# The order of the softmax steps within an attention slot, on three engines

### Which function is being tuned?

```python
# attention: 4 query heads of 128, one key/value head, 128 context rows
xn = rmsnorm(layernorm(x), scale)
q  = rope(einsum(xn, q_w)) * 128 ** -0.5
k, v = rope(kv[0]), kv[1]                       # from the context
probs = softmax(where(mask, q @ k.T, MASK_FILL))
x = x + tanh(g_xattn) * einsum(probs @ v, out_w)
# feed-forward, inner width 1536; weights in blocks of 32 at 4 bits
h = act_qdq(layernorm(x))                       # one scale for the whole tensor
up, gate = act_qdq(h @ w_up.T), act_qdq(h @ w_gate.T)
gate = act_qdq(gate * sigmoid_qdq(gate))
x = x + tanh(g_ffn) * (act_qdq(gate * up) @ w_down.T)
```

### Which lines change?

Four things move within a slot; no instruction is added or taken away. VectorE takes the row maxima of a tile at the end of the slot before, where its scores are already ordered by then, and otherwise after the maximum of deviations (`furthest`). ScalarE takes the exponentials ahead of `norm_row`, and the high half of the probabilities ahead of `values_high` and `deviations`. GpSimd takes the gate weight product first, and normalises the probabilities ahead of `row_low`. The square-root table load stays behind the last exponentials.

```diff
@@ VectorE
+            for t in softmax_at(0):
+                row_max(t)
             x_rows(3 * TPC, 4 * TPC)
 
             for m in range(TILES):
-                for t in softmax_at(m):
-                    row_max(t)
                 if m > 1:
                     furthest(m - 2)
+                for t in softmax_at(m):
+                    if not scored_by(t, m - 1):
+                        row_max(t)
                 if m > 0:
                     residual(m - 1)
                 if m + HEAD_AHEAD < TILES:
                     rope(m + HEAD_AHEAD)
                 for t in softmax_at(m):
                     row_inverse(t)
+                for t in softmax_at(m + 1):
+                    if scored_by(t, m):
+                        row_max(t)
                 if m < NH:
                     values_low(1, m)
@@ ScalarE
             for m in range(TILES):
+                for t in softmax_at(m):
+                    exps(t)
+                if TILES - 1 in softmax_at(m):
+                    nc.scalar.activation(ca, ident[:, 0:BATCH], ACT.Sqrt)
                 if m + ROW_AHEAD < TILES:
                     if m % TPC == 0:
                         act.wait_ge(steps, marks[f"row{m + ROW_AHEAD}"])
                     norm_row(m + ROW_AHEAD)
                 for t in softmax_at(m):
-                    exps(t)
-                if TILES - 1 in softmax_at(m):
-                    nc.scalar.activation(ca, ident[:, 0:BATCH], ACT.Sqrt)
+                    probs_high(t)
                 if m < NH:
                     values_high(1, m)
                 if m > 0:
@@
-                for t in softmax_at(m):
-                    probs_high(t)
                 if gate_turn(m, 3):
                     gate_high(*gate_turn(m, 3))
@@ GpSimd
             for m in range(TILES):
+                if gate_turn(m, 3):
+                    gate_value(*gate_turn(m, 3))
+                for t in softmax_at(m):
+                    normalise(t)
                 if m + ROW_AHEAD < TILES:
                     row_low(m + ROW_AHEAD)
-                for t in softmax_at(m):
-                    normalise(t)
                 if gate_turn(m, 4):
                     gate_low(*gate_turn(m, 4))
-                if gate_turn(m, 3):
-                    gate_value(*gate_turn(m, 3))
                 for t in softmax_at(m):
                     probs_low(t)
@@
+def scored_by(t, m):
+    return t <= 2 or (m >= 0 and any(t in scores_at(i) for i in range(m + 1)))
```

### Where does the old version spend its time?

How to read it: one execution, slowest core, us unless ns; L and a number is a source line. 1 busy time by engine, 2 the same in 40 slices (tenths; PEclk the granted TensorE clock), 3 DMA queues, 4 the chain that set the end, 5 groups by cost and what they waited for, 6 DMA issues and landing times.

```text
span 1126.6 us, 15707 instructions
## 1 busy us (share of the span) xinstructions
PE 1014.0 (90%) x4979; PEld 500.4 (44%) x4979; DVE 867.3 (77%) x1413; ACT 602.9 (54%) x993; POOL 140.5 (12%) x132
## 2 busy tenths in 40 slices
PE   3999899998999999999999999997002999999998
PEld 2555566564744444444444444443000444444443
DVE  6997887745778899877688899999899944455551
ACT  4667776655323233233899996766899222121220
POOL 1356566562000000000000000000000000000000
PEclk9999999999999999999999999999556999999999
DMA  9966977657476556678988862243995555444440
GB/s 281 316 121 152 219 186 161 154 138 174 152 206 195 155 171 189 192 251 238 258 292 305 293 228 112 104 156 124 248 370 190 187 187 187 156 167 158 144 157 37
DMA packets 197602, 217.26 MB, mean 193 GB/s; under 512 B 141234, under 2 KB 150706, under 8 KB 195378
## 3 DMA queue, kind: packets, MB, share of 16 engines
q1 hardware_dynamic: 196736, 216.57, 63.6%
q10 hardware_dynamic: 818, 0.13, 0.1%
HBM read 106.56 MB, written 76.55 MB: 163 GB/s over the span
## 4 chain that ended last, share of the span: by engine, by line
PE 82%; issue 9%; DVE 4%; DMA 2%; ACT 2%; POOL 1%; SPq 0%; ACTq 0%; POOLq 0%; DVEq 0%
PE bank L1318 42%; PE bank L1392 19%; PE bank L1236 6%; PE bank L1265 5%; PE bank L1411 3%; PE bank L1253 2%; PE bank L1251 2%; PE bank L1333 1%; DMA arena<-arena 1%; POOL arena L1448 1%; ACT arena L1007 1%; DMA arena<-in_L_xattn_rms_scale 1%; PE bank L1206 0%; PE bank L1248 0%; PE bank L1221 0%
## 5 line engine op out<-in xcount | busy, mean ns | idle before, releaser
L1318 PE MATMUL bank<-arena 128*128 (+1 forms) x2232 | 481.9, 379 | 0.0
L1318 PEld LDWEIGHTS bank<-arena 128*128 128x128 f16 x2232 | 218.4, 98 | 263.1
L1392 PE MATMUL bank<-arena 128*128 128x512 f16 x1008 | 217.7, 379 | 0.0
L1117 ACT ACTIVATE arena<-bank,arena 128x512 f32<-128x512 f32 x180 | 125.1, 706 | 149.1 <-PE bank L1318 110.2
L1392 PEld LDWEIGHTS bank<-arena 128*128 128x128 f16 x1008 | 98.6, 98 | 118.9
L1182 ACT ACTIVATE arena<-arena 128x1024 int16<-128x1024 f32 x42 | 48.3, 1151 | 161.6 <-DMA arena<-up_scratch 134.6
L902 DVE SCALAR_TENSOR_TENSOR arena<-arena 128x1024 int16<-128x1024 int16 x47 | 60.1, 1280 | 74.9 <-ACT arena L1182 74.6
L1236 PE MATMUL bank<-arena 128*128 128x512 f16 x384 | 89.3, 384 | 3.9 <-DVE arena L537 2.8
L1201 PE MATMUL bank<-arena 128*128 128x512 f16 (+1 forms) x67 | 17.5, 416 | 82.6 <-DVE arena L866 82.6
L1265 PE MATMUL bank<-arena 128*128 128x512 f16 x384 | 89.3, 384 | 2.5 <-DMA arena<-arena 2.5
L1432 POOL PARTITION_ALL_REDUCE arena<-arena x6 | 3.6, 596 | 602.5 <-DVE arena L748 258.3
(11 more groups left out here) (206 smaller groups left out, 1289.4 us busy)
## 6 DMA issues: line engine op xcount, KB each, us to landing
arena<-up_scratch SPq DMA_DIRECT2D x84, 512.0 KB, 5.0
gate_scratch<-arena SPq DMA_DIRECT2D x48, 512.0 KB, 3.8
arena<-gate_scratch SPq DMA_DIRECT2D x48, 512.0 KB, 5.0
up_scratch<-arena SPq DMA_DIRECT2D x48, 512.0 KB, 3.7
h_scratch<-arena SPq DMA_DIRECT2D x8, 1024.0 KB, 5.1
arena<-h_scratch SPq DMA_DIRECT2D x8, 1024.0 KB, 4.9
arena<-in_x SPq DMA_DIRECT2D x7, 1024.0 KB, 10.6
out<-arena SPq DMA_DIRECT2D x7, 1024.0 KB, 4.4
```

The source lines that it names most:

```text
L1117: nc.scalar.activation(STG[:, k % 3, o % 2, :], banks[o % MM][:, :], ACT.Copy, scale=(u_undo if up else g_undo)[:, o:o + 1]).then_inc(stg_ ...
L1318: last = nc.tensor.matmul(banks[o % MM][:, :], W[:, W_AT[o], a, k, :], XT[:, cx, x_part, k, :], start=i == 0, stop=i == 3 * KD - 1)
L1392: last = nc.tensor.matmul(banks[par * TPC + tt][:, :], part[:, par, o, tt * P:(tt + 1) * P], WD[:, o // KD, :, a, o % KD, :], start=i == 0 ...
```

### How fast was the old version?

| what | value |
|---|---|
| median of three runs | 1127.28 us |
| the profiled execution: its own time, its span | 1128.42 us, 1126.6 us |
| busy in the span: TensorE, VectorE, ScalarE, GpSimd | 90%, 77%, 54%, 12% |
| mean granted TensorE clock | 0.959 of full speed |
| attention stage | 0 to about 275 us |
| 80 to 120 us: TensorE, VectorE, ScalarE, GpSimd busy | 40.00, 32.57, 28.45, 25.34 us |
| 160 to 200 us: the same | 40.00, 31.80, 30.31, 24.28 us |
| a slot of TensorE between 130 and 240 us, from the chain of waits | 7.18 us, twelve query matmuls in 2.59 us of it |
| ScalarE's deviations of one tile (L1023, L1026) | 0.73, 0.63 and 0.19 us |

### Did it help?

Run time stayed within half a per cent, up by 0.33%.

| | kernel before | changed kernel |
|---|---|---|
| median of 20 runs each, taken side by side | 1124.76 us | 1128.45 us |
| ratio, 95% interval | | 1.0033 [1.0021, 1.0046] |
| the profiled execution: its own time, its span | 1128.42 us, 1126.6 us | 1125.86 us, 1124.1 us |
| mean granted TensorE clock of that execution | 0.959 | 0.962 |

The changed kernel is slower by 0.33%, 3.7 us. The two profiled executions stand the other way round: that of before took 3.7 us more than its kernel's median, that of after 2.6 us less. So their spans can't be subtracted. Behind the last output product of the attention, where the change touches almost nothing, they took 853.1 and 851.2 us; up to its end they took 273.5 and 272.9 us. What can be compared is who waits for whom.

What follows compares the result with a forecast made beforehand. The prediction took TensorE to set the attention's pace. From 1127.3 us it took off 3.5 us at TensorE's wait near 124 us and added 2.5 us at the tail: 1126.3 us, between 1121.5 and 1131.

Steps and rivals of the forecast that it cites:

- TensorE sets the pace and time moves only where it waits: Attention stage: TensorE busy all 40.00 us from 160 to 200 us; time can move only at 123.5 us and at the end.
- VectorE's waits for exponentials would go: Before 123.5 us: VectorE twice waited 3.08 us for late exponentials; most of the 6.2 us was expected to go.
- TensorE's wait of 2.83 us near 124 us was for VectorE's rope: At 123.5 us: TensorE was said to wait 2.83 us because VectorE's rope came late, after its waits for exponentials.
- 3.5 us would be gained there: At 123.5 us: 3.5 us of gain, after VectorE's new waits of about 0.7 us a slot for deviations.
- 4.6 us were there to be had: At 123.5 us: 2.83 us of wait, plus twelve matmuls in 4.42 us against 2.59 us elsewhere, 4.6 us in all.
- The tail: Last attention tiles: ScalarE's step between exponentials grows from 3.6 to 5.1 us; last transposing DMA and product 2.5 us later.
- The rival named in the prediction: Attention: ScalarE's loop reaches 6.6 us, rope stays late, 4.6 us stall stays, tail adds 2.5 to 4: 1131 us; slower, 0.23.

### Why was the prediction wrong?

The main cause of the measured outcome is one of the moves alone: the high half of the probabilities placed ahead of `values_high` and `deviations` on ScalarE. That instruction needs a row that VectorE has to invert and GpSimd to normalise just before. Before, 1.55 us of deviations filled this wait; now ScalarE stood idle, 56.7 us in 29 waits instead of 15.1 us in 18, with work behind it that VectorE wanted. With only this move undone the kernel took 1121.79 us, 0.9974 [0.9956, 0.9992] of the kernel before; with it, 1128.45 us, 1.0033 [1.0021, 1.0046]. The moves that are left (exponentials first, maxima sooner, weight product first) thus gained about 0.26%, 2.9 us, and this one took some 6.6 us (0.59 points of 1124.8 us). The two times were not taken side by side, but their intervals are far apart.

The wait costs more than its length because each engine takes its work in order: no instruction of ScalarE's slot ran ahead of the waiting one in any trace here. The Trainium skill, on the page "Perfetto Trace Analysis", section "Tensor Engine Instruction (MATMUL, LD_WEIGHTS)", says the same, that ACT, DVE and GPSIMD are strict FIFO.

The lateness reaches TensorE through SyncE's queue. Its query product in slot 9, near 124 us, needs row tiles that the queue transposes by DMA. These stand behind the load of a piece of w_down, which waits for a sum on ScalarE, and behind the probabilities of an earlier slot. The load was issued at 104.41 us before, 107.32 in the changed kernel and 102.59 with the move undone; the probabilities at 107.15, 109.05 and 105.32 us; the last row transposes at 118.73, 120.33 and 118.31 us. TensorE waited 2.83, 2.67 and 0.97 us for them, the first two times with the clock fallen behind the wait. With the move undone the attention's last output product ended 5.4 us sooner than in the changed kernel, 3.3 us of it from this place and 2.1 us from the tail.

Point by point:

- **That TensorE sets the pace and time moves only where it waits** held for the attention. In a stretch such as 160 to 200 us TensorE was busy for 39.99 of 40 us in the changed kernel too.
- **That VectorE's waits for exponentials would go** held: 5.0 us instead of 15.7 up to 280 us.
- **That TensorE's wait of 2.83 us near 124 us was for VectorE's rope** is the step that failed first. The profile of the kernel before names rope because a rope ended at 126.18 us, just ahead of the product at 126.34. But that was the rope of the product before, and the one that is needed had ended at 115.26 us. What TensorE waited for was the last row tile's transposes: issued at 118.73 us, they took 7.4 us and landed at 126.1. Two other traces bear it out: there the same product began at 125.73 and 125.28 us, while the rope in question began at 125.95 us or ended at 125.62. The prediction put no term on this path, and the change made it later: 126.4 us in the changed kernel.
- **That 3.5 us would be gained there**, with waits for deviations of 0.7 us a slot given back and nothing for the value products, failed too: TensorE waited 2.67 us instead of 2.83. VectorE's waits for deviations came to 25.1 us (before 4.9) and those for value products to 7.2 us (before 0.2), so that its rope ran only 0.25 us sooner, and ScalarE, waiting itself, made the load of w_down 2.9 us and the probabilities 1.9 us later in SyncE's queue.
- **That 4.6 us were there to be had** rested on one execution, which took 3.7 us more than its kernel's median. Another trace of the same program up to that point has a wait of 1.25 us and no fall of the clock. The changed kernel, and two variants of it with the high half put back only in the tail or only in slots 4 to 24, showed 2.57 to 2.67 us each time, with the clock fallen. The sum also set 4.42 us, a duration of the timeline, against 2.59 us of the chain of waits; on the timeline twelve matmuls at full clock take 2.75, which makes 4.5 us.
- **The tail** was right in the step: between two tiles' exponentials it grew from 3.59 to 4.96 us, as forecast (3.6 to 5.1), and the last low half on GpSimd began 2.2 us later (265.26 against 263.06 us). The price of 2.5 us isn't shown. The tail's order alone on the kernel before measured +0.09% [-0.08, +0.26], about 1 us, with 2.5 us still inside the interval; undone alone on the changed kernel it left 1.0027 [1.0007, 1.0046]. The last product didn't end later by as much as its probabilities: in the old order TensorE idled 2.50 us for the last tile and ran it in 4.45 us; in the new one it waited 2.22 us for VectorE's residual and ran the last two in 5.58 us at full clock.
- **The rival named in the prediction**, that ScalarE's new loop keeps rope late, the stall stays and the tail adds its part, came nearest, at too low a chance. The stall stayed, but not by rope, and ScalarE was not short of time (30.64 us busy of 40 from 160 to 200 us), it waited. Its 1131 us is 3.7 us above the 1127.3 us it starts from, and 3.7 us is what was measured; with the tail at about 1 us by its median, that is in part luck.

Two runs bear on the queue. With only the sum over a piece of w_down moved ahead of the high half, the changed kernel gained nothing (1128.64 us, 1.0040 [1.0024, 1.0056]): the next load left 1.3 us sooner, the last row transposes did not. With that sum moved to the end of ScalarE's slot, the kernel before became slower (1130.51 us, 1.0057 [1.0036, 1.0079]), and its last row transposes were issued 4.7 us later, though most of that was there before the moved sum began. So it is shown that TensorE waits for this queue, and not shown that one sum's place decides how long.

How the 6.6 us are shared is open. By medians the value products have the largest share that was isolated: with only them back ahead of the high half the kernel took 1126.70 us, 1.0013 [0.9997, 1.0028], while putting back slots 4 to 24 alone gave 1128.27 us, 1.0029 [1.0013, 1.0046]. The three partial reversals (value products, slots 4 to 24, tail) give back about 2.2, 0.4 and 0.7 us by their medians (differences of the ratios from 1.0033), half of what the full one does, and none of these differences is clear of noise. Open, too, is why the last transposing DMA took 3.13 us with the whole move undone and 4.73 us with only the tail put back, and how the 0.26% gained is shared among the three other moves: none was run apart.

### What carries over to other kernels?

Before an instruction is moved earlier in an in-order engine's slot, ask when its input is ready, not when its output is wanted: filler work ahead of a waiting instruction is free, and the same work behind it makes every consumer late. Where a profile names one releaser for an engine's wait, look in the program for what the wait needs, and in other traces for whether the engine ever ran ahead of the named event: here the named rope ended 0.16 us before the product and was not needed by it. And don't take a stall's price from one trace: compare the profiled execution's own time with the median first.

### What did the runs show of the hardware?

After idle times of nearly one length TensorE's clock sometimes fell and sometimes did not. Twelve query matmuls took 4.42, 4.32 and 4.37 us after 2.83, 2.67 and 2.67 us of idleness, and 4.44 us after only 2.07 us; but after 2.46 us they took 2.75 us, the time at full clock:

```profile
128.27 2.75 PE L1242 MATMUL bank<-arena 128*128 128x512 f16 x12 [2.46 <-DMA arena<-arena]
```

That is the kernel with the w_down sum first. At the end of the attention the same was seen after one and the same idle time, 2.21 us: two output products took 5.34 us with the tail's order changed alone, and 7.03 us with the w_down sum first. The fall went to the lower of the two levels, 1.2 GHz (granted 0.50 of full speed from 127 to 128 us in the kernel before), and cost 1.6 to 1.7 us, so a stall of 2 to 3 us can cost 2 or 4.5. The Trainium skill, page "TensorE: Matmul & The Clock Gate", section "What's actually happening", calls the number of matmuls run cold at a kernel's start "run-variable"; behind stalls within a kernel these traces show the same.
